# Adding the second group's expert rows in the placing transfer, with the choice weights carried in the listed rows

**Trace summary.** One profiled execution on the slowest core, in us unless ns is written; L12 is line 12 of the kernel. 1 busy time (PEld: TensorE's weight loads), 2 busy tenths in 40 slices (PEclk: granted clock), 3 DMA queues, 4 the chain that ended last, 5 costly groups with the idle time before them and its releaser, 6 DMA issues.

```text
span 2379.8 us, 44342 instructions
## 1 busy us (share of the span) xinstructions
PE 2192.7 (92%) x12537; PEld 1112.0 (47%) x12537; DVE 1762.5 (74%) x3365; ACT 1612.8 (68%) x3612; POOL 1035.6 (44%) x886
## 2 busy tenths in 40 slices
PE   5999999999999999999999999999699999998884
PEld 3433333433343343334334334333177778876663
DVE  4788889798888979888887887897146533347776
ACT  1177776876877787787777778777645455665654
POOL 3120321225355344535534543444466776554442
PEclk6599999999999999999999999999899999999997
DMA  6323453333555344364444445554466686889996
GB/s 176 89 50 81 113 109 87 95 105 86 145 145 124 110 140 128 86 166 137 102 123 136 124 107 148 151 166 163 156 200 199 185 286 203 282 264 288 281 285 216
DMA packets 210346, 371.29 MB, mean 156 GB/s; under 512 B 32512, under 2 KB 150016, under 8 KB 205888
## 3 DMA queue, kind: packets, MB, share of 16 engines
q1 hardware_dynamic: 181784, 291.46, 44.9%
q0 software_dynamic: 27552, 75.40, 8.7%
q10 hardware_dynamic: 776, 1.59, 0.3%
HBM read 204.84 MB, written 135.69 MB: 143 GB/s over the span
## 4 chain that ended last, share of the span: by engine, by line
PE 65%; DVE 18%; DMA 7%; issue 4%; SPq 3%; ACT 2%; POOL 2%; ACTq 0%; DVEq 0%; POOLq 0%
PE ps_a L931 21%; PE ps_o L949 17%; DVE maxima_sb L1166 12%; PE ps_b L852 6%; PE ps_a L1694 4%; PE ps_b L921 4%; PE ps_b L862 3%; DMA back_sb<-y_dram 3%; PE ps_b L1716 2%; PE ps_b L1694 2%; PE ps_a L1681 2%; DVE w_gu_sb L2021 1%; PE ps_o L1716 1%; DMA y_dram<-y_rows_sb,spot_sb 1%; ACT probs_sb L795 1%
## 5 line engine op out<-in xcount | busy, mean ns | idle before, releaser
L1166 DVE TENSOR_REDUCE maxima_sb<-ps_a 128x1 f32<-128x1024 f32 x1024 | 1228.9, 1219 | 239.5 <-PE ps_a L931 233.8
L795 ACT ACTIVATE probs_sb<-ps_b 128x512 f32<-128x512 f32 x2013 | 1077.1, 601 | 313.0 <-PE ps_b L921 307.1
L931 PE MATMUL ps_a<-k_stack_sb,q_stack_sb 48*128 48x512 f32 x2048 | 731.2, 454 | 69.9 <-DVE maxima_sb L1166 47.7
L921 PE MATMUL ps_b<-q_stack_sb,k_stack_sb 50*128 50x512 f32 x2013 | 753.4, 453 | 2.4 <-ACT probs_sb L795 1.8
L931 PEld LDWEIGHTS ps_a<-k_stack_sb,q_stack_sb 48*128 48x128 f32 x2048 | 311.2, 191 | 654.8 <-DVE maxima_sb L1166 363.9
L949 PE MATMUL ps_o<-probs_sb,v_sb_sb 128*32 128x512 f32 x4096 | 548.1, 607 | 0.8 <-ACT probs_sb L795 0.5
L1549 POOL DMA_INDIRECT y_dram<-y_rows_sb,spot_sb x318 | 312.6, 983 | 247.0 <-ACT y_rows_sb L1615 216.3
L921 PEld LDWEIGHTS ps_b<-q_stack_sb,k_stack_sb 50*128 50x128 f32 x2013 | 311.3, 185 | 73.2 <-ACT probs_sb L795 69.1
L172 POOL DMA_INDIRECT rows_dram<-stage_sb,listed_sb x208 | 201.1, 967 | 324.4 <-PE ps_o L949 302.1
L1694 PE MATMUL ps_a<-w_gu_sb,x_cols_sb 128*128 x848 | 220.6, 383 | 2.8 <-ACT x_cols_sb L1603 2.3
L403 POOL TENSOR_TENSOR feat_qk_sb<-feat_qk_sb,trig_sb 128x1024 f32<-128x1024 f32 x30 | 71.2, 2375 | 324.7 <-DMA swapped_sb<-feat_qk_sb 233.5
(11 more groups left out here) (240 smaller groups left out, 2403.7 us busy)
## 6 DMA issues: line engine op xcount, KB each, us to landing
x_rows_sb<-rows_dram SPq DMA_DIRECT2D x318, 128.5 KB
back_sb<-y_dram SPq DMA_DIRECT2D x80, 256.0 KB
parts_dram<-parts_q_sb SPq DMA_DIRECT2D x16, 1024.0 KB, 4.0
parts_dram<-parts_k_sb SPq DMA_DIRECT2D x16, 1024.0 KB, 4.7
w_gu_sb<-w_gu SPq DMA_DIRECT2D x16, 1024.0 KB, 6.7
swapped_sb<-feat_qk_sb SPq DMA_DIRECT2D x62, 256.0 KB, 3.9
q_stack_sb<-parts_dram SPq DMA_DIRECT2D x62, 256.0 KB, 4.8
k_stack_sb<-parts_dram SPq DMA_DIRECT2D x62, 256.0 KB, 7.1
```

Of the source, the lines that this page charges most:

```text
L795: act.activation(probs[t % NPR][:, j, :], src[:, :], ACT.Exp, scale=float(DH) ** -0.5).then_inc(s_bdrain, 1)
L921: pe.matmul(out[:, :], k_stack[u % NSTK][lo:lo + XROWS, jj, kc * P:(kc + 1) * P].bitcast(F32R), q_stack[u % NSTK][lo:lo + XROWS, jj, qh * ...
L931: ins = pe.matmul(out[:, kh, :], q_stack[u % NSTK][lo:lo + ROWS, jj, qt * P:(qt + 1) * P].bitcast(F32R), k_stack[u % NSTK][lo:lo + ROWS, j ...
L1166: vec.tensor_reduce(maxima[u % 2][:, 1 - k, i:i + 1], src[:, :, :].rearrange("p a q -> p (a q)"), AX.X, ALU.max).then_inc(s_adrain, 1)
```

**Old kernel.**

| | us |
|---|---|
| time, median of three runs | 2380.31 |
| profiled execution, span | 2379.8 |
| TensorE busy | 2192.7 (92%) |
| VectorE busy | 1762.5 (74%) |
| ScalarE busy | 1612.8 (68%) |
| GpSimd busy | 1035.6 (44%) |
| placings, GpSimd busy, 318 of them | 312.6 |
| combining adds, VectorE busy, the 160 of the largest group | 77.6 |

**Task.**

```python
scores = softmax(x2 @ router_w)
expert_weights, expert_indices = lax.top_k(scores, 2)
order = jnp.argsort(expert_indices.reshape(-1))
tok = flat_t[order]; xs = x2[tok]
gate, up = ragged_dot(xs, wg, sizes), ragged_dot(xs, wu, sizes)
ys = ragged_dot(silu(gate) * up, wd, sizes)
ys = ys * flat_w[order][:, None]
group = zeros_like(x2).at[tok].add(ys)
...
x = layernorm(x + (group0 * 2 + group1 * 2) / 4)
```

**Change tried.** Each listed row now ends in three columns: the place and the token's two choice weights, one per group. VectorE's product multiplies by the row's weight as well. Both groups place into one table of results: the first group writes, the second group's transfers add to what is there, and the first of these waits until all of the first group's have landed. A token tile is then fetched once, when the second group's rows for its sequence are placed, and added to the token rows without a weight. The token rows come in eight loads of 1 MB instead of 64 of 128 KB. The loads of listed rows wait for the product instead of for the place column's copy.

```diff
-ROW = D + 1
+TAG = 1 + 2
+ROW = D + TAG
...
-            pool.tensor_tensor(keep["weight"][:, 1, :, tile], by(exps[:, n * NE:]),
-                               keep["weight"][:, 0, :, tile], ALU.mult).then_inc(s_route, 1)
+            pool.tensor_tensor(weight(1), by(exps[:, n * NE:]), weight(0), ALU.mult).then_inc(s_route, 1)
...
-                    pool.tensor_copy(rows[:, :, D:ROW].bitcast(I32), keep["place"][:, :, m:m + 1]).then_inc(s_marked, 1)
+                    pool.tensor_copy(rows[:, :, D:ROW], keep["tag"][:, :, m, :]).then_inc(s_marked, 1)
...
-                sp.wait_ge(s_spot, n - NXG + 1)
+                sp.wait_ge(s_hid, n - NXG + 1)
...
+            def bases():
+                for b in range(nb):
+                    yield NT + FIRST_AT + 2 * KC * b
+                    if b == 0:
+                        sp.wait_ge(s_gu, NT)
+                    sp.dma_start(acc[:, b * KC:(b + 1) * KC, :],
+                                 dram["x1"][b * L:(b + 1) * L, :].rearrange("(t p) d -> p t d", p=P)).then_inc(s_base[b], 16)
+
             def combined():
-                for n, (slot, which, t) in enumerate(uses):
+                for t, slot in enumerate(uses):
                     yield slot
...
-                    if which == 0:
-                        rows = dram["y"][0]
-                    else:
-                        rows = dram["y"][1]
-                        if t % KC == 0:
-                            stored(sp, NT + n_covered(t // KC) - 1)
...
-                        if which == 0:
-                            sp.dma_start(acc[:, t, :], dram["x1"][t * P:(t + 1) * P, :]).then_inc(s_use[r], 16)
+                    if t % KC == 0:
+                        stored(sp, NT + n_covered(t // KC) - 1)
...
                 pool.wait_ge(s_yr, n + 1)
-                pool.indirect_dma_start(dram["y"][n // NT],
-                                        bass.IndirectOffsetOnAxis(ap=spot[n % NSP][:, :], axis=0),
-                                        y_rows[n % NY][:, :], None).then_inc(s_placed[n % NY], 16)
+                if n == NT:
+                    stored(pool, NT - 1)
+                pool.indirect_dma_start(dram["y"], bass.IndirectOffsetOnAxis(ap=spot[n % NSP][:, :], axis=0),
+                                        y_rows[n % NY][:, :], None,
+                                        compute_op=ALU.bypass if n < NT else ALU.add).then_inc(s_placed[n % NY], 16)
...
-                    vec.tensor_tensor(hidden[n % NGU][:, :], gate[n % NGU][:, :], ps_g[n % NGU][:, HID:2 * HID],
-                                      ALU.mult).then_inc(s_hid, 1)
+                    vec.scalar_tensor_tensor(hidden[n % NGU][:, :], gate[n % NGU][:, :], tag[:, 1 + g:2 + g],
+                                             ps_g[n % NGU][:, HID:2 * HID], ALU.mult, ALU.mult).then_inc(s_hid, 1)
...
-                        vec.scalar_tensor_tensor(acc[:, t, :], rows[:, kk, :], keep["weight"][:, kk, which, t:t + 1], acc[:, t, :],
-                                                 ALU.mult, ALU.add).then_inc(s_add, 1)
+                        vec.tensor_tensor(acc[:, t, :], rows[:, kk, :], acc[:, t, :], ALU.add).then_inc(s_add, 1)
```

More of the change, by code:

```diff
@@ L230, in program @@
             "listed": sb("listed", [P, TOPK, NG, 2 * KC], I32),
-            "weight": sb("weight", [P, TOPK, NG, nb * KC]),
             "spill": sb("spill", [P, NG, NE]),
@@ L234, in program @@
             "consts": sb("consts", [P, width]),
-            "place": sb("place", [P, TOPK, nb * KC], I32),
+            "tag": sb("tag", [P, TOPK, nb * KC, TAG]),
         }
@@ L359, in program @@
         consts = keep["consts"]
-        last_use = lambda b: max(slot for slot, which, t in uses if which and t // KC == b)
+        last_use = lambda b: uses[b * KC + KC - 1]
         scale_at = lambda b: last_use(b) + ADD_LAG + 5
@@ L449, in choose @@
             by = lambda x: x.rearrange("p (t g) -> p g t", g=NG)
+            weight = lambda kk: keep["tag"][:, kk, tile, 1:TAG].rearrange("p t g -> p g t")
             pool.wait_ge(s_route, at + 2)
@@ L452, in choose @@
                 pool.wait_ge(s_rank, RANK_STEPS * (b - 1))
-            pool.tensor_scalar(keep["weight"][:, 0, :, tile], by(denom[:, :]), 0.5, None, ALU.mult).then_inc(s_route, 1)
+            pool.tensor_scalar(weight(0), by(denom[:, :]), 0.5, None, ALU.mult).then_inc(s_route, 1)
             for kk in range(TOPK):
@@ L1146, in attention_vector @@
             for kk in range(TOPK):
-                vec.tensor_scalar(keep["place"][:, kk, :], con("iota")[:, 0:nb * KC], float(TOPK * P), con("spots")[:, kk:kk + 1],
+                vec.tensor_scalar(keep["tag"][:, kk, :, 0], con("iota")[:, 0:nb * KC], float(TOPK * P), con("spots")[:, kk:kk + 1],
                                   ALU.mult, ALU.add).then_inc(s_set, 1)
@@ L1342, in program @@
             b, i = divmod(t, KC)
[L1343 to L1349, removed]
+            uses.append(NT + n_covered(b) + LAST_AT + (2 if b < nb - 2 else 1) * i)
+        assert uses == sorted(uses)
+        n_ring = TT - KC
+        s_base = [sem(f"x1_in{b}") for b in range(nb)]
         s_use = [sem(f"ring_in{i}") for i in range(len(ring))]
         s_end = [sem(f"end_in{i}") for i in range(KC)]
[L1352 to L1356, removed]
         s_w0, s_d0 = sem("w_gu0_in"), sem("w_d0_in")
         s_w1, s_d1 = [sem(f"w_gu1_in{c}") for c in range(WCHUNK)], [sem(f"w_d1_in{c}") for c in range(WCHUNK)]
-        s_cuts, s_spot = sem("cuts_step"), sem("spot_made")
+        s_cuts = sem("cuts_step")
         s_x = [sem(f"x_rows_in{i}") for i in range(NXG)]
@@ L1503, in weights @@
                     load_down(sp, 1, c)
+            def bases():
[5 more added lines that the diff above has]
+                                 dram["x1"][b * L:(b + 1) * L, :].rearrange("(t p) d -> p t d", p=P)).then_inc(s_base[b], 16)
             def combined():
-                for n, (slot, which, t) in enumerate(uses):
+                for t, slot in enumerate(uses):
                     yield slot
-                    if n == 0:
-                        sp.wait_ge(s_gu, NT)
-                        stored(sp, NT - 1)
-                    if which == 0:
-                        rows = dram["y"][0]
-                    else:
-                        rows = dram["y"][1]
-                        if t % KC == 0:
-                            stored(sp, NT + n_covered(t // KC) - 1)
[L1517 to L1521, removed]
-                        if which == 0:
-                            sp.dma_start(acc[:, t, :], dram["x1"][t * P:(t + 1) * P, :]).then_inc(s_use[r], 16)
+                    if t % KC == 0:
+                        stored(sp, NT + n_covered(t // KC) - 1)
+                    rows = dram["y"][t * P * TOPK:(t + 1) * P * TOPK, :].rearrange("(p k) d -> p k d", k=TOPK)
+                    if t < n_ring:
+                        r = t % len(ring)
+                        if t >= len(ring):
+                            sp.wait_ge(s_add, TOPK * (t - len(ring) + 1))
                         sp.dma_start(ring[r], rows).then_inc(s_use[r], 16)
@@ L1535, in written @@
                                  acc[:, b * KC:(b + 1) * KC, :]).then_inc(s_out, 16)
-            going = [paced(x()) for x in (chain, stages, weights, combined, written)]
+            going = [paced(x()) for x in (chain, stages, weights, bases, combined, written)]
             for n in range(2, SLOTS + AHEAD):
@@ L1556, in mark @@
                 pool.wait_ge(s_again[i], 16 * use_of_place[m])
-                pool.tensor_copy(back[i][:, :, D:ROW].bitcast(I32), keep["place"][:, :, n:n + 1]).then_inc(s_remarked, 1)
+                pool.tensor_copy(back[i][:, :, D:ROW], keep["tag"][:, :, n, :]).then_inc(s_remarked, 1)
             def scatter(m, kk):
@@ L1573, in listing @@
                     yield MARK_AT + (m - KC) // 2
+                    if m == KC:
+                        pool.wait_ge(s_route, ROUTE_STEPS * (nb - 1) + 6)
                     mark(m)
@@ L1834, in drains @@
                     vec.wait_ge(s_table, table_steps[0])
-                    vec.scalar_tensor_tensor(to.bitcast(I32), ps_id[:, 0:2 * P].rearrange("p (h n) -> p h n", h=2), con("pid"), to,
+                    vec.scalar_tensor_tensor(to, ps_id[:, 0:2 * P].rearrange("p (h n) -> p h n", h=2), con("pid"), to,
                                              ALU.is_gt, ALU.mult).then_inc(s_cdrain, 1)
@@ L1988, in tile_work @@
                         placed(vec, n - NSP)
-                    place = x_rows[n % NXG][:, D:ROW].bitcast(I32)
+                    tag = x_rows[n % NXG][:, D:ROW]
                     if n < EARLY:
-                        vec.tensor_copy(spot[n % NSP][:, :], place).then_inc(s_spot, 1)
+                        vec.tensor_copy(spot[n % NSP][:, :], tag[:, 0:1])
                     else:
@@ L1994, in tile_work @@
                             vec.wait_ge(s_cdrain, c_no["C", g] + 1)
```

(32 more changed lines are left out.)

**Effect.** New time over old: 0.9963, so close to no change.

The changed kernel takes 2373.43 us (median of 20 runs) against 2381.74 us (20 runs): a ratio of 0.9963 with a 95% interval of 0.995 to 0.9976. It is faster by 8 us, 0.37%. The time lies within the range of 2320 to 2385 us, but 35 us were forecast, and the change by over 0.5% that was called likeliest did not come.

The account below looks back on a forecast made before the run. Transfer time was to bound 2100 to 2340 us: fetches 134 plus placings 74 make 208 us, against 216 before and TensorE's 190. Taking 1.80 us a tile, 35 us off, it expected 2345 us, between 2320 and 2385.

Parts of the forecast that it names:

- the sum: From 2100 to 2340 us: fetches' 134 us plus placings' 74 us give 208, under today's 216 and over TensorE's 190.
- the stage was paced by fetches ahead of VectorE's line of work: Second group, 2100 to 2340 us: waits for fetched rows delay TensorE through in-order VectorE; combining costs 50 us.
- TensorE was to set the pace: Second group, 2100 to 2340 us: with placing undoubled the transfers take 171 us, under TensorE's 190 at 1.67 us a tile.
- the fetches' share of transfer time would fall from 178 to about 134 us: Hardware queue, 2100 to 2340 us: half of about 103 fetches' 26.4 MB gone, a quarter of its 74.2% share.
- adding doubles a placing's transfer time, 37 to 74 us: Second group's placings, 2100 to 2340 us: reading target rows, adding and writing doubles their 15.5% share, 37 us, to 74.
- the likeliest case: Whole kernel: faster by over 0.5%, chance 0.70, with 1.80 us a tile in the second group, 35 us off.
- the first tiles, ahead of any combining, would lose nothing: Second group's start, from about 2040 us: only TensorE paces, 36 placings in 60 us; no loss was counted there.
- the rival, a dearer issue that paces all 159 tiles: GpSimd's second-group placings: adding far dearer in issue or landing, 2.4 us each, 382 us against about 315; slower, chance 0.18.
- the shorter adds: Tail of the kernel: part of a few us either way, given no size of its own.
- the slower landing of the last rows: Last landing of placed rows: slower, part of a few us either way, given no size of its own.
- the wait between the groups: Between first and second group: part of a few us either way, given no size of its own.

**Why the prediction was right in its direction and wrong in its size.**

The main cause of the measured outcome: an adding placing (GpSimd's indirect transfer of a tile's 128 result rows into the table) keeps the transfer engines busy nearly three times as long as a plain one, 0.92 us of all 16 engines against 0.34, and that takes back most of what fetching each token tile once sets free. The stage of the second group, from the start of its first placing to that of its last, took 318.1 us before and 306.9 us after the change. With the second group's placings turned into plain writes, and all else as changed, it took 282.0 us, and the kernel took 2353.7 us instead of 2373.4. A fetch of 256 KB of result rows landed 5.6 us after its issue by the median in the changed kernel, and 3.9 us with plain writes.

So the stage gained 11 us where 35 were forecast. That the time lies inside the stated range is owed to the range's width of 65 us, not to the sum.

**That the stage was paced by fetches ahead of VectorE's line of work, worth 50 us at most: right in the mechanism, too large in the size.** Fetching once instead of twice, with plain placings, shortened the stage by 36 us, and VectorE's waits for fetched rows fell from 91.5 to 26.6 us. But with placings no dearer than before TensorE was to set the pace, at 1.67 us a tile; it was 1.83 us. What held it there no run isolates. One candidate is a part of the change that stood in every run: the loads of listed rows wait for VectorE's product, and from 2040 to 2340 us SyncE stood 51.6 us at that in the changed kernel and 39.2 us with plain writes, where it waited 0.8 us for the place column before.

**That the fetches' share of transfer time would fall from 178 to about 134 us in the 240 us from 2100 to 2340: right.** It was 56.9% of 240 us, 137 us, with more tiles in them, 125 placings instead of 113.

**That adding doubles a placing's transfer time, 37 to 74 us in the same 240: this is the step that failed.** It was 48.4% of 240 us, 116 us, for 125 placings: 0.93 us each, where 15.5% for 113 placings is 0.33 us. With 0.93 us for the 114 placings of the forecast's sum the term is 106 us, and 106 and 134 are 240 us, over the 216 us that it set for the kernel before: the prediction's own sum, with the measured price in it, gives no gain from that limit. The doubling was an assumption without a row behind it, and the likeliest case hung on it.

The sum itself is not the whole account either, since past the first 36 tiles the stage did get shorter, by 20 us. There the engines ran at a share of 1.05 instead of 0.91 and VectorE waited less. Half as many fetches through the same six buffers can lie further ahead of their use, which would explain it; no run isolates that.

**That the first tiles, ahead of any combining, would lose nothing: wrong, a term that the prediction left out.** The first 36 tiles took 61.7 us before, 70.6 us after the change and 60.5 us with plain writes, so 9 of the 24 us that are missing from the forecast were lost there, and by the adding. The chain of work that ended last passes there through one fetch of listed rows:

```profile
2050.90 13.88 DMA x_rows_sb<-rows_dram
```

With plain writes such a fetch stands in it with 9.7 us. The issue alone doesn't hold these tiles: with the same bytes added in fewer rows, at an issue and gap of 1.70 us, they took 69.5 us; with half the bytes at the unchanged issue 67.0 us, which is 36 times its 1.86 us.

**That the rival, a dearer issue that paces all 159 tiles, needed 2.4 us a placing: half right.** The issue did become dearer, 1.55 us with a gap of 0.30 us in place of 0.96, and in 118 of 155 cases GpSimd went from one placing straight to the next. That looks like the limit in a list of waits, but easing it alone gains nothing: with the same bytes added in 64 rows of 2 KB, and GpSimd able to go at 1.70 us, the kernel took 2376.4 us, as slow as the changed one. With plain transfers and GpSimd slowed by filler work to 1.77 us a placing the stage took 287.3 us, 5 more than without. The issue is a second limit that stands close behind: with half the bytes added the stage ran at the issue's pace, 295.3 us, and at this issue no cheaper transfer would get it lower. Plain transfers at the full 1.86 us were not tried.

**Small terms.** The tail after the last placing is 31.2 us as before, so the shorter adds (0.43 instead of 0.49 us each) and the slower landing of the last rows (7.9 instead of 5.5 us in the chain) about cancel there. At the wait between the groups GpSimd stood idle 2.63 us once, where 0.67 us is usual just ahead of it. VectorE's product with the row's weight takes 0.34 instead of 0.28 us, whose price no run isolates.

That the wait between the groups is needed fits the Trainium skill, "DMA: Bandwidth & Descriptors", section "Rules for kernel authors": an accumulating transfer reads its destination and writes it later, and nothing guards the bytes between, so one waits for the earlier transfer. No run here tried without. The same page, section "SWDGE vs HWDGE vs iDMA", ties accumulating transfers to GpSimd; here all adding went by GpSimd's queue, and another engine wasn't tried.

**What to carry to other kernels.**

Moving an add into a transfer trades an engine's work for transfer time, and in a stage whose transfer engines are 90% busy the second may be the dearer: here one adding placing of 128 KB cost 0.92 us of all engines against 0.33 us plain, 0.6 us more, where the tile's fetches fell by some 0.4 to 0.5 (the hardware queue's share by the tile, 1.60 us before, 1.18 with plain writes, 1.07 changed). Price such an operation in isolation, with the plain form in the same place, before building on it. An engine that goes straight from one issue to the next need not be the limit: slow it further, or lighten it, and see whether the time follows. And count the stretch in which the new form costs and its gain has not begun: here the first 36 tiles, 9 us.

**What the runs showed of the hardware that was not expected.**

An adding indirect transfer takes 1.55 us to issue for 128 rows of 1 KB and the same 1.55 us for 128 rows of 512 bytes, but 1.40 us for 64 rows of 2 KB; the plain one takes 0.96 us for 128 rows. So half the bytes in the same rows left the issue as it was, and half the rows at twice the length took 0.15 us off.

In transfer time an adding placing took 0.92 us of the 16 engines for 128 KB in 1 KB rows, 0.83 us for the same bytes in 2 KB rows, and 0.61 us for half the bytes in 512-byte rows, against 0.34 us for the plain 128 KB. Its packets are about 143 a placing in the records (79 with the 64 longer rows), where a plain one has 48.

The profile's count of bytes doesn't show the reads that adding makes. The line of the page of the changed kernel, and with it that of plain writes, which agree in both figures but not in the rate:

```profile
HBM read 188.39 MB, written 136.03 MB: 136 GB/s over the span
```

```profile
HBM read 188.39 MB, written 136.03 MB: 138 GB/s over the span
```

So the rate in GB/s misleads here: from 2100 to 2140 us it is 180 at a busy share of 0.96 in the changed kernel, and 228 at a share of 0.74 with plain writes. The busy share, not the bytes, tells how full the engines are.
